# Bounding how far the row gathers run ahead of their consumer in a graph network's edge stages

### Which function is being tuned?

```python
def mesh_conv(x, src, dst, ea, w1, b1, g, bt, w2, b2):          # twice
    m = jnp.concatenate([x[dst], x[src], ea], axis=-1) @ w1 + b1
    m = jax.nn.silu(group_norm(m, g, bt))
    m = m @ w2 + b2
    out = jax.ops.segment_sum(m, dst, num_segments=n)
    ...
# attention, 8 heads
logits = (q[dst] * k[src]).sum(-1) * scale + (edge_attr @ ew + eb)
pe = jnp.exp(logits - amax[dst])                                # softmax over the edges of a node
o = jax.ops.segment_sum(w[:, :, None] * v[src], dst, num_segments=n)
# GAT, 4 heads
e  = _leaky_relu(e_src[src] + e_dst[dst])
h_neigh = segment_sum(softmax(e)  * h_src[src], dst)
e2 = _leaky_relu(e_edge + e_dst[dst])
h_edge_agg = segment_sum(softmax(e2) * (X_edge @ W_edge.T), dst)
```

### What does the change do?

Each quad of gathers gets a further wait. In the convolutions the wait for the buffer is replaced by one for the pre-activation of the quad three back (all quads up to g-3 done before the gathers of quad g). In the attention the gathers of quad g also wait until VectorE has multiplied the gathered keys of quad g-2 (`part_ready`); in the GAT until ScalarE has copied the edge products of quad g-5 (`edge_copied`).

```diff
@@ conv_edges
     GQ, WQ, PQ = RB * BQ, 4, 6
+    LEAD = 2
@@
                 for k in range(BQ):
-                    done(pool, z_ready, b.quad(k) - GQ + 1)
+                    done(pool, z_ready, b.quad(k) - LEAD)
                     settle(pool, st.passed)
                     for t in range(QT):
                         pool.indirect_dma_start(
@@ attention_edges
     GQ, WQ, PQ = RB * BQ, 4, 4
+    LEAD = 4 if gat else 1
@@
                     done(pool, val_ready, b.quad(k) - GQ + 1)
+                    if gat:
+                        done(pool, edge_copied, b.quad(k) - LEAD)
+                    else:
+                        done(pool, part_ready, b.quad(k) - LEAD)
                     settle(pool, st.passed)
```

### What does the profiler show before the change?

The page is one execution under the profiler, slowest core; times in us unless marked ns, Lnnn a source line. Parts: engine busy times, 40 slices in busy tenths (PEclk is TensorE's granted clock), DMA queues, the critical chain, the costliest instruction groups (busy, mean ns, idle before and its releaser), DMA issues. The chain is left out here.

```text
span 14293.9 us, 223370 instructions
## 1 busy us (share of the span) xinstructions
PE 8815.9 (62%) x44330; PEld 6905.8 (48%) x44330; DVE 6723.1 (47%) x13576; ACT 4189.3 (29%) x19328; POOL 6561.8 (46%) x6618
## 2 busy tenths in 40 slices
PE   3666666665466666666355566656537777877774
PEld 2444444443344444444344444544326666766663
DVE  4555555555455555555544444444453333333334
ACT  0333333333233333333112222222103333333332
POOL 4455455453455555455155555555214444444441
PEclk7777777777777777777667777777657777777776
DMA  3333333332233333333244444444224334343332
GB/s 100 85 87 85 86 86 85 86 85 60 76 87 85 86 87 85 85 86 86 68 128 127 127 126 126 129 127 126 82 58 89 87 88 87 87 88 88 86 88 72
DMA packets 1712203, 1318.42 MB, mean 92 GB/s; under 512 B 623557, under 2 KB 1489167, under 8 KB 1711481
## 3 DMA queue, kind: packets, MB, share of 16 engines
q1 hardware_dynamic: 1471910, 772.17, 19.9%
q0 software_dynamic: 237088, 539.87, 15.0%
q10 hardware_dynamic: 2610, 1.32, 0.0%
HBM read 1252.35 MB, written 60.09 MB: 92 GB/s over the span
## 5 line engine op out<-in xcount | busy, mean ns | idle before, releaser
L530 POOL DMA_INDIRECT conv_gath<-b,conv_idx x3232 | 3249.9, 1006 | 3355.9 <-DMA conv_n<-in_n_b 2388.6
L566 PE MATMUL conv_sums<-conv_hot,conv_m 128*128 128x128 f32 x6464 | 1449.7, 374 | 1998.4 <-ACT conv_m L619 1272.6
L890 POOL DMA_INDIRECT gat_gath<-g,gat_idx x1616 | 1601.7, 991 | 2112.3 <-DVE gat_val L1143 1228.0
L566 PEld LDWEIGHTS conv_sums<-conv_hot,conv_m 128*128 128x128 f32 x6464 | 1257.4, 272 | 2437.5 <-issue 1342.3
L890 POOL DMA_INDIRECT attn_gath<-kv,attn_idx x1616 | 1578.5, 977 | 1761.0 <-DVE attn_val L1143 968.8
L654 DVE TENSOR_REDUCE conv_var<-conv_sq 128x32 f32<-128x512 f32 x808 | 550.4, 681 | 2811.6 <-ACT conv_sq L596 2355.7
L605 ACT ACTIVATE acc<-conv_sums,acc 128x1 f32 x3232 | 844.9, 261 | 2280.7 <-remote 1736.2
L552 PEld LDWEIGHTS conv_z<-conv_win,conv_hotT 128*128 128x128 f32 x6464 | 992.6, 215 | 823.3 <-issue 804.7
L552 PE MATMUL conv_z<-conv_win,conv_hotT 128*128 128x128 f32 x6464 | 1013.2, 297 | 324.1 <-issue 296.2
L921 PE MATMUL gat_p_edge<-weta,gat_xeT 128*128 128x136 f32 x3232 | 904.4, 373 | 321.1 <-ACT gat_edge L992 177.1
L1012 ACT COPY small<-attn_smalls 40x127 f32 x1616 | 417.4, 258 | 2315.4 <-remote 1441.1
(11 more groups left out here) (364 smaller groups left out, 16363.5 us busy)
## 6 DMA issues: line engine op xcount, KB each, us to landing
conv_win<-a SPq DMA_DIRECT2D x3232, 64.0 KB
conv_places<-places SPq DMA_DIRECT2D x202, 512.0 KB
attn_win<-q SPq DMA_DIRECT2D x1616, 64.0 KB
gat_xeT<-in_xeT SPq DMA_DIRECT2D x404, 256.0 KB
conv_gath<-b,conv_idx POOLq DMA_INDIRECT x3232
attn_places<-places SPq DMA_DIRECT2D x101, 512.0 KB
gat_places<-places SPq DMA_DIRECT2D x404, 128.0 KB
attn_gath<-kv,attn_idx POOLq DMA_INDIRECT x1616
```

The source lines that it names most:

```text
L530: pool.indirect_dma_start(gath[:, b.c * BQ + k, t, :], None, b_table, bass.IndirectOffsetOnAxis(ap=idx[:, b.c, k * QT + t:k * QT + t + 1], ...
L566: mm = nc.tensor.matmul(sums[so][:, t * P:(t + 1) * P], m[:, k, t * P:(t + 1) * P], hot[:, k, t, :], start=True, stop=True)
L890: pool.indirect_dma_start(gath[:, b.c * BQ + k, t, :], None, table, bass.IndirectOffsetOnAxis(ap=idx[:, b.c, k * QT + t:k * QT + t + 1], a ...
```

### How long did it take before?

| | |
|---|---|
| median of 3 runs | 14287.39 us (14284.91 to 14292.15) |
| the profiled execution, own time / span | 14295.65 us / 14293.9 us |
| TensorE matmul busy | 8815.9 us (62%) |
| VectorE busy | 6723.1 us (47%) |
| GpSimd busy | 6561.8 us (46%) |
| ScalarE busy | 4189.3 us (29%) |
| mean granted TensorE clock | 0.723 of full speed |
| DMA | 1318.42 MB, mean 92 GB/s |

### Did it help?

Change in run time: -7.4%.

The changed kernel took 13228.11 us (median of 8 runs, 13174.89 to 13256.79) against 14286.15 us before (8 runs): ratio 0.9258, 95% interval 0.9244 to 0.9272, 1058 us less. The forecast was 14120 us, with a range of 13830 to 14400 us: the direction came true, the size was off by six times (166 us forecast).

What follows compares the result with a forecast made beforehand. The prediction took latency, not an engine, to bound the edge stages. Savings of 140 us in attention and 60 us in convolutions, against 30 us of late gathers, summed to -170 us: 14120 us, range 13830 to 14400 us.

Steps and rivals of the forecast that it cites:

- Running gathers hold back whatever feeds the engines.: Attention and convolutions: an unproved reading of stalls in which several engines stand still together; "remote" waits in attention are 1086.0 us.
- In the convolutions no gain from order alone: Convolutions: the new wait moves the gathers' start by some 3 us and leaves 1 us before use, gaining nothing by itself.
- 0.3 us on each of 202 batches: Convolutions: saving put on each batch, 60 us in all.
- 0.8 us is saved on each of 177 stalls: Attention: lead shrinks from about four quads to two, so further gathers do not prolong a stall; 140 us saved.
- 30 us for late gathers: Cost of gathers arriving late, set against the savings of 140 us and 60 us.
- the new condition is met about when the old one is: GAT: edges copied four back is met about when the value buffer is free, twelve back, so nothing moves.
- The other side: Convolutions and attention: short lead makes quads late, 1 us a batch, 303 us less a little, 14500 us; chance slower 0.28.

### Why was the prediction wrong in size and right in direction?

The main cause of the 1058 us: while GpSimd issues indirect gathers back to back, the other engines come almost to a stand (in the convolutions 22.3 instructions started per us beside the first gather of a run, 2.2 beside the twelfth, 1.6 beside the sixteenth), and the new waits cut those runs, from 16 gathers to 12 and 4 in the convolutions. With the gathers of both convolutions left out but for the first three batches, a batch took 18.5 us instead of 31.2 us (the latter on a chip where the kernel before is 2% slower). With nothing but a pause of 1.82 us after each four gathers, put into the convolutions of the kernel before, the time fell by 748 us (ratio 0.9465), more than the 622 us that the change gave those two stages.

- **"Running gathers hold back whatever feeds the engines."** The forecast's reading. That gathers hold the others back is right, and now shown by the two runs above. In a third, a gathered row had 128 bytes in place of 512 and the time did not move (14260.79 against 14269.91 us), so it is not the bytes; GpSimd's issuing and the handling of the equally many packets were not parted. What exactly is held back stays open: in a stall instructions that wait for nothing come in steps of about 0.71 us on SyncE and TensorE together, which would fit instructions that reach the engines too slowly. No run tried that, and the trace can't settle it: its instruction queues have no packet at all between 4121 and 4153 us, around the stall looked at.
- **"In the convolutions no gain from order alone", and 0.3 us on each of 202 batches, 60 us in all.** This is the step that failed: 622 us were measured, 3.1 us a batch. The forecast saw only that the new wait moves the start of a batch's gathers, and overlooked that the wait stands at each quad and that the one at the fourth quad stops GpSimd after twelve gathers for about 3 us (202 times, 621.0 us), in which the others recover. With the wait once per batch, at the same start, the runs were 16 long and the kernel took 14088.39 us, ratio 1.0063; with it at the first and third quad they were too, and it took 14340.16 us, ratio 1.0046. A wait that doesn't cut the run gives nothing, and costs: 32.9 and 33.6 us a batch against 31.2 us before.
- **Attention: the lead shrinks to two quads, and 0.8 us is saved on each of 177 stalls, less 30 us for late gathers.** The mechanism held, the sum was too small: 110 us net forecast, 325 us measured. The stalls before instructions on gathered rows, 1274.0 us in 175 over the stage, became 1073.0 us in 174: 1.1 us less each and 201 us in all, where 140 us were forecast; the late gathers cost 11.7 us. The rest of the 325 us lies in waits that the forecast did not count. With a lead of 4 quads in place of 1 the runs of gathers were as before the change and the kernel took 13318.33 us, ratio 0.951 against 0.9258: the whole gain hangs on the lead being short enough to cut them.
- **GAT: the new condition is met about when the old one is, so nothing moves.** 50 us were measured, little, but the reading was not right: the new wait held GpSimd 139 times (492.1 us), and the runs of 4, 8 and 12 gathers became runs of 8. The time of gathers beside which the others hardly start anything fell by 191 us there and by 464 us in attention, which gained 325 us: such time is not worth the same in each stage, and why GAT gained so little was not looked into.
- **The other side: 1 us a batch lost by late gathers.** Did not occur. TensorE waited 62.3 us for gathered rows in both convolutions together (31.4 us before), VectorE 11.7 us in attention.

That the direction came true owes something to luck: the convolutions gave most of the gain, and there the forecast gave the change a guessed 0.3 us a batch, with no row behind it. The trace of before had GpSimd's 20 us of gathers (16 x 1.25) in one piece and 11 us of pause in each batch of 31.2 us, and, in a batch looked at closely, VectorE and ScalarE at zero late in the run; the forecast looked at such a stall in attention alone.

TensorE's granted clock rose with it: 0.73 before and 0.77 after from 4000 to 6000 us, in the second convolution; there 0.86 with the blind pauses; 0.95 without gathers in the first. In the batch shown it was 1.00, 2.4 GHz, while TensorE was busy throughout, and 0.50, 1.2 GHz, in the 5 us in which the run of gathers left it 0.85 us of work. TensorE's busy time fell from 8815.9 to 8390.0 us for the same instructions. How much of that lay on the path was not separated.

### What carries over to other kernels?

Where GpSimd issues many indirect DMAs, look at the other engines' instruction counts beside each run of them, not at busy shares: if they fall toward zero as the run goes on, cut the run, by a wait that really stops GpSimd or by a plain pause. Here pauses of 1.82 us after every four gathers and one stop of 3 us after twelve both paid, and runs of 16 did not. Check in the timeline that the wait does stop it; one whose condition is always met is no cut. In this kernel prefetching further than the consumer needed was not free: the gathers issued ahead held the other engines up.

### What did the runs show of the hardware?

- A gather of 128 rows occupied GpSimd for 0.94 to 0.95 us and followed the one before by 1.25 us (medians), with 128, 512, 528 or 1024 bytes a row.
- Runs of gathers slow all other engines, SyncE's issuing of DMAs among them: in the batch looked at four window loads of it took 5.8 us in place of 1.9 us. There SyncE ran again 1.2 us and ScalarE 2.7 us after the last gather.
- The Trainium skill, "SBUF — State Buffer", section Who interferes with whom, says that a DMA never contends with a compute engine, and that VectorE can keep GpSimd from writing descriptors. This case shows the other direction, on engines that share no port with GpSimd by that page's table: TensorE and ScalarE slowed while GpSimd issued (with VectorE, which shares a port pair with it there, and SyncE, which the table doesn't have).
- The Trainium skill, "Runtime: NRT & Kernel Launch", section Instruction fetch mechanics, says that instructions are streamed ahead by DMA and that crossing from one block of them to the next is mostly hidden. No run here shows whether that stream is what the gathers delay.
